# Batch and group normalisation of 16 images on one core: outputs beside the ring instead of in it, stored two images at a time

**Profiler page.** How to read it: one execution, slowest core, us unless ns; L and a number is a source line. 1 busy time by engine, 2 the same in 40 slices (tenths; PEclk the granted TensorE clock), 3 DMA queues, 4 the chain that set the end, 5 groups by cost and what they waited for, 6 DMA issues and landing times.

```text
span 1355.9 us, 13270 instructions
## 1 busy us (share of the span) xinstructions
PE 736.0 (54%) x2882; PEld 295.1 (22%) x2882; DVE 780.4 (58%) x1892; ACT 816.5 (60%) x950; POOL 547.1 (40%) x568
## 2 busy tenths in 40 slices
PE   0666345654556545466454664446645366535566
PEld 0222111221212222122111222112222122212222
DVE  7566554655546555466654665545765357555474
ACT  0775457654577545675456764567645576546766
POOL 0053344443444434454343543435434354334441
PEclk9987678876787767887667886778767787667888
DMA  9899999999999999999999999999999999999998
GB/s 378 344 404 398 421 392 394 391 394 419 390 396 388 393 420 403 397 389 396 420 392 398 399 403 413 393 396 389 397 420 388 392 384 398 389 421 389 401 416 338
DMA packets 135418, 536.99 MB, mean 396 GB/s; under 512 B 4336, under 2 KB 4336, under 8 KB 135408
## 3 DMA queue, kind: packets, MB, share of 16 engines
q1 hardware_dynamic: 69936, 276.83, 52.8%
q10 hardware_dynamic: 65472, 260.05, 47.4%
HBM read 268.44 MB, written 268.44 MB: 396 GB/s over the span
## 4 chain that ended last, share of the span: by engine, by line
DMA 58%; PE 17%; issue 9%; DVE 7%; ACT 6%; SPq 1%; DVEq 0%; ACTq 0%
DMA slots<-in_x_dram 33%; DMA out_dram<-slots 25%; PE flush L456 9%; ACT slots L376 5%; PE small_ps L420 3%; ACT fresh L373 1%; PE stay L452 1%; PE small_ps L430 1%; PE stay L453 1%; PE small_ps L431 1%; DVE stats L511 1%; DVE dev L556 1%; DVE by_image L541 1%; DVE spread L530 1%; DVE dev L528 1%
## 5 line engine op out<-in xcount | busy, mean ns | idle before, releaser
L511 DVE BATCH_NORM_STATS2 stats<-slots 128x6 f32<-128x512 f32 x1024 | 630.7, 679 | 522.4 <-DMA slots<-in_x_dram 519.4
L376 ACT ACTIVATE slots<-slots,out_bias,out_scale 128x1024 f32<-128x1024 f32 x512 | 622.4, 1246 | 1.6 <-DVE out_bias L567 1.3
L349 POOL TENSOR_TENSOR sums<-fresh,sums 128x512 f32<-128x512 f32 x360 | 459.5, 1276 | 333.5 <-ACT fresh L373 333.5
L456 PE MATMUL flush<-slots,weights 128*64 128x512 f32 x1536 | 441.8, 696 | 40.2 <-ACT fresh L373 39.0
L373 ACT ACTIVATE fresh<-flush,group_bias 128x512 f32<-128x512 f32 x360 | 247.6, 688 | 52.7 <-PE flush L456 52.7
L420 PE MATMUL small_ps<-spread,group_avg 128*128 128x64 f32 x64 | 21.8, 443 | 380.4 <-DVE spread L530 380.4
L388 ACT ACTIVATE by_image<-by_image,eps 128x16 f32<-128x16 f32 x32 | 9.8, 307 | 325.3 <-DVE by_image L534 324.5
L456 PEld LDWEIGHTS flush<-slots,weights 128*64 128x64 f32 x1536 | 128.6, 156 | 296.9 <-issue 149.9
L329 POOL COPY group_mean<-mean_now 128x16 f32 (+1 forms) x32 | 7.0, 220 | 448.4 <-DVE group_bias L547 448.4
L452 PE MATMUL stay<-slots,weights 128*64 128x512 f32 x512 | 139.1, 605 | 0.0
L453 PE MATMUL stay<-minus_mean,weights 128*64 128x512 f32 x512 | 138.1, 593 | 0.0
(11 more groups left out here) (54 smaller groups left out, 244.6 us busy)
## 6 DMA issues: line engine op xcount, KB each, us to landing
slots<-in_x_dram SPq DMA_DIRECT2D x127, 2048.0 KB, 14.2
out_dram<-slots ACTq DMA_DIRECT2D x124, 2048.0 KB, 14.7
out_dram<-slots SPq DMA_DIRECT2D x16, 512.0 KB, 5.0
slots<-in_x_dram SPq DMA_DIRECT2D x4, 512.0 KB, 6.9
```

Source lines behind the costliest of these rows:

```text
L349: pool.tensor_tensor(into, fresh[:, k % FRESH_BUFS, :], into, ALU.add).then_inc(added, 1)
L376: nc.scalar.activation(out_in_ring(u, i), image_in_ring(u, i), ACT.Identity, bias=out_bias[:, u % 2, i:i + 1], scale=out_scale[:, u % 2, i ...
L456: nc.tensor.matmul(into, weight, source, start=True, stop=True).then_inc(image_summed, 1)
L511: last = V.bn_stats(stats[:, u % 2, k * BLOCK_STATS:(k + 1) * BLOCK_STATS], source)
```

**Starting point.**

| what | value |
|---|---|
| time, median of 3 runs | 1353.27 us (1345.78 to 1357.33) |
| the profiled execution's own time | 1357.61 us |
| its span | 1355.9 us |
| mean granted TensorE clock | 0.762 |
| busy: PE, DVE, ACT, POOL | 736.0, 780.4, 816.5, 547.1 us (54%, 58%, 60%, 40%) |
| moved by DMA | 536.99 MB, mean 396 GB/s |
| loads of 2048 KB: issue to landing, median | 14.2 us (x127) |
| stores of 2048 KB: issue to landing, median | 14.7 us (x124) |

**Reference program.**

```python
x = normal(16, 64, 256, 256)            # B, C, W, H, float32

def _gn(v, G=32, eps=1e-5):
    B_, C_, H_, W_ = v.shape
    g = v.reshape(B_, G, C_ // G, H_, W_)
    m = jnp.mean(g, axis=(2, 3, 4), keepdims=True)
    s = jnp.var(g, axis=(2, 3, 4), keepdims=True)
    return ((g - m) / jnp.sqrt(s + eps)).reshape(v.shape)

def _L0_conv_ref(x):
    EPS = 0.001
    x1 = x.sum(axis=1)
    m = x1 != 0
    mf = m.astype(x.dtype)
    n = mf.sum(axis=(1, 2))
    Nmax = n.max()
    pad = Nmax - n
    total = (B * Nmax).astype(x.dtype)
    ...
    mean = sum_c / total
    ...
    inv = 1.0 / jnp.sqrt(var + EPS)
    xn = x * inv[None, :, None, None]
    out = jnp.where(m[:, None, :, :], xn, x)
    ...
    return out

out = x + _L0_conv_ref(_gn(x))
```

**Patch.** Outputs no longer overwrite the input. They go to eight image places beside the ring (four places of two images each, `OUT_PLACES`), and are stored two images (1 MB) at a time. ScalarE waits for the earlier store from an output place before it writes there. A ring tile is free for the next load when its outputs are made and TensorE has summed its images (`tile_free`), whether or not anything has been stored. ScalarE makes an image's output before it takes that image's sum, not after. In the last unit the outputs of the first fourteen images go to the ring places of the unit before it, whose inputs are no longer needed, and those of the last two to the first output place; so the last unit's order of sums is the plain one, and the final counts come after all its outputs are made.

```diff
--- before.py
+++ after.py
@@ -18,6 +18,7 @@
 HALVES = 2
 TILE_IMAGES = 4
 RING = 8
+STORE_IMAGES = 2
 PLACES = 10
 FRESH_BUFS = 3
 FLUSH_BANKS = 3
@@ -68,13 +69,12 @@
-    APART = TILE_IMAGES
-    def sum_order(u):
-        return list(range(B)) if u < LAST else list(range(APART, B)) + list(range(APART))
-    def flush_order(u):
-        return [i for i in sum_order(u) if i in flushed]
+    OUT_PLACES = (PLACES - RING) * TILE_IMAGES // STORE_IMAGES
+    UNIT_STORES = B // STORE_IMAGES
+    USES = UNIT_STORES // OUT_PLACES
+    ASIDE = B - 2
+    assert UNIT_STORES % OUT_PLACES == 0 and (B - ASIDE) * N * 4 == B * BLK and B - ASIDE <= STORE_IMAGES
     x_rows, out_rows = (t.rearrange("b c w h -> b (c w h)").rearrange("b (u p n) -> u p b n", u=UNITS, p=P) for t in (x, out))
@@ -134,9 +134,8 @@
         mask = held[:, 0:HALF // 2].bitcast(U8).rearrange("p (a n) -> p a n", a=HALVES)
-        APART_PLACE, NOT_ZERO = RING, RING + 1
-        not_zero = slots[:, NOT_ZERO * TILE_N:NOT_ZERO * TILE_N + B * BLK // 4].bitcast(U8).rearrange(
-            "p (k n) -> p k n", k=B)
+        NOT_ZERO = (LAST - 1) % LAP * B + ASIDE
+        not_zero = slots[:, NOT_ZERO * N:NOT_ZERO * N + B * BLK // 4].bitcast(U8).rearrange("p (k n) -> p k n", k=B)
         first_g = held[:, 6144:6144 + UNITS * B]
         first_work = held[:, 6656:6656 + UNITS * B]
         tile_sums = held[:, 7168:7168 + UNITS * HALVES]
@@ -155,7 +154,7 @@
         consts_ready = sem("consts_ready")
         matrices_ready = sem("matrices_ready")
         loaded = [sem(f"loaded{i}") for i in range(RING)]
-        stored = [sem(f"stored{i}") for i in range(RING)]
+        stored = [sem(f"stored{i}") for i in range(OUT_PLACES)]
         summed = sem("summed")
         dve_step = sem("dve_step")
         small_in = sem("small_in")
@@ -170,6 +169,7 @@
         added = sem("added")
         compared = sem("compared")
         out_ready = sem("out_ready")
+        tile_free = sem("tile_free")
         counted = sem("counted")
         flag_ready = sem("flag_ready")
         last_loaded = [sem(f"last_loaded{i}") for i in range(TILE_IMAGES)]
@@ -207,8 +207,16 @@
         def triples(u):
             return stats[:, u % 2, :].rearrange("p (i f t) -> p i f t", i=B, t=TRIPLE)
-        def out_in_ring(u, i):
-            return in_place(APART_PLACE)[:, i, :] if u == LAST and i < APART else image_in_ring(u, i)
+        def out_places(k):
+            at = RING * TILE_N + k * STORE_IMAGES * N
+            return slots[:, at:at + STORE_IMAGES * N].rearrange("p (i n) -> p i n", i=STORE_IMAGES)
+        def out_place(u, i):
+            if u < LAST:
+                return out_places(i // STORE_IMAGES % OUT_PLACES)[:, i % STORE_IMAGES, :]
+            return out_places(0)[:, i - ASIDE, :] if i >= ASIDE else image_in_ring(LAST - 1, i)
         def in_turn(value, it, by_unit):
@@ -219,10 +227,10 @@
         def wait_for_sum(engine, u, i, it=None):
-            engine.wait_ge(image_summed, in_turn((u * B + sum_order(u).index(i) + 1) * BLOCKS, it, B * BLOCKS))
+            engine.wait_ge(image_summed, in_turn((u * B + i + 1) * BLOCKS, it, B * BLOCKS))
         def bank_of(u, i):
-            return flush[(u * ADDS + flush_order(u).index(i)) % FLUSH_BANKS][:, :]
+            return flush[(u * ADDS + flushed.index(i)) % FLUSH_BANKS][:, :]
         def taken_with(u, i):
             return u * len(flushed) + flushed.index(i) + 1
@@ -233,11 +241,11 @@
             if u < LAST:
                 engine.wait_ge(taken, in_turn(taken_with(u, i), it, ADDS))
             else:
-                engine.wait_ge(compared, flush_order(u).index(i) + 1)
+                engine.wait_ge(compared, flushed.index(i) + 1)
         def wait_for_all_stores(engine):
-            for j in range(TILES - RING, TILES - UNIT_TILES):
-                engine.wait_ge(stored[j % RING], 16 * (j // RING + 1))
+            for k in range(OUT_PLACES):
+                engine.wait_ge(stored[k], 16 * LAST * USES)
             engine.wait_ge(last_stored, 16 * B)
         block = ctx.enter_context(nc.Block())
@@ -245,9 +253,14 @@
         @block.sync
         def _(sp):
+            def wait_for_place(j, it=None):
+                sp.wait_ge(tile_free, in_turn(j - RING + 1, it, UNIT_TILES))
             def load(j, it=None):
                 if j >= RING:
-                    sp.wait_ge(stored[j % RING], 16 * (j // RING) if it is None else it * 16 + 16 * (j // RING))
+                    wait_for_place(j, it)
                 sp.dma_start(in_ring(j), in_dram(x_rows, j, it)).then_inc(loaded[j % RING], 16)
             for j in range(RING):
@@ -257,14 +270,14 @@
                     load(j, it)
             for j in range(TILES - RING, TILES - 1):
                 load(j)
-            sp.wait_ge(stored[(TILES - 1) % RING], 16 * ((TILES - 1) // RING))
+            wait_for_place(TILES - 1)
             for i in range(TILE_IMAGES):
                 sp.dma_start(in_ring(TILES - 1)[:, i, :], in_dram(x_rows, TILES - 1)[:, i, :]).then_inc(last_loaded[i], 16)
             for i in range(B):
                 sp.wait_ge(out_ready, LAST * B + i + 1)
-                sp.dma_start(out_rows[LAST, :, i, :], out_in_ring(LAST, i)).then_inc(last_stored, 16)
+                sp.dma_start(out_rows[LAST, :, i, :], out_place(LAST, i)).then_inc(last_stored, 16)
             sp.wait_ge(flag_ready, 1)
             any_left_out = sp.value_load(left_out[0:1, 0:1], min_val=0, max_val=B * W * H)
@@ -333,7 +346,7 @@
                 if u:
                     wait_for_sum(pool, u - 1, 0, it)
                 parts = [list(range(w * EVERY, (w + 1) * EVERY)) for w in range(WEIGHT_PARTS)]
-                for part in sorted(parts, key=lambda part: sum_order(u).index(part[0])):
+                for part in sorted(parts, key=lambda part: part[0]):
                     if u < LAST:
                         weigh(u, part[0], EVERY, pair_sum[:, :]).then_inc(weights_ready, 1)
                     else:
@@ -373,14 +386,30 @@
                 nc.scalar.activation(into, bank_of(u, i), ACT.Identity, bias=group_bias[:, u % 2, i:i + 1]).then_inc(taken, 1)
             def put_out(u, i):
-                nc.scalar.activation(out_in_ring(u, i), image_in_ring(u, i), ACT.Identity, bias=out_bias[:, u % 2, i:i + 1],
+                nc.scalar.activation(out_place(u, i), image_in_ring(u, i), ACT.Identity, bias=out_bias[:, u % 2, i:i + 1],
                                      scale=out_scale[:, u % 2, i:i + 1]).then_inc(out_ready, 1)
-            def store(u, t, it):
-                j = u * UNIT_TILES + t
-                act.wait_ge(out_ready, in_turn((j + 1) * TILE_IMAGES, it, B))
-                act.dma_start(in_dram(out_rows, j, it), in_ring(j)).then_inc(stored[j % RING], 16)
+            def wait_for_out_places(u, k, it):
+                n = u * UNIT_STORES + k
+                if n >= OUT_PLACES:
+                    act.wait_ge(stored[k % OUT_PLACES], in_turn(16 * (n // OUT_PLACES), it, 16 * USES))
+            def store(u, k, it):
+                act.wait_ge(out_ready, in_turn(u * B + (k + 1) * STORE_IMAGES, it, B))
+                at = slice(k * STORE_IMAGES, (k + 1) * STORE_IMAGES)
+                if it is None:
+                    into = out_rows[u, :, at, :]
+                else:
+                    into = out_rows[bass.ds(it * LAP + u, 1), :, at, :].rearrange("o p i n -> (o p) i n")
+                act.dma_start(into, out_places(k % OUT_PLACES)).then_inc(stored[k % OUT_PLACES], 16)
+            def free(u, t, it):
+                wait_for_sum(act, u, (t + 1) * TILE_IMAGES - 1, it)
+                act.sem_inc(tile_free, 1)
             def unit(u, it=None):
@@ -389,16 +418,24 @@
                 act.wait_ge(small_out, in_turn(u * SMALLS + 4, it, SMALLS))
                 nc.scalar.activation(bn_std, bn_var_ps, ACT.Sqrt, bias=eps[:, 1:2]).then_inc(sqrt_out, 1)
                 act.wait_ge(scale_ready, in_turn((u + 1) * 2, it, 2))
+                if u == LAST:
+                    wait_for_sum(act, LAST - 1, B - 1)
                 for i in range(B):
-                    if u < LAST or i >= APART:
+                    if u < LAST and i % STORE_IMAGES == 0:
+                        wait_for_out_places(u, i // STORE_IMAGES, it)
+                    if u == LAST and i == ASIDE:
+                        act.wait_ge(stored[0], 16 * LAST * USES)
+                    put_out(u, i)
+                    if u < LAST and i in flushed:
                         wait_for_sum(act, u, i, it)
-                    if u < LAST and i in flushed:
                         take(u, i, it)
-                    put_out(u, i)
+                    if u < LAST and i and i % STORE_IMAGES == 0:
+                        store(u, i // STORE_IMAGES - 1, it)
                     if u < LAST and i and i % TILE_IMAGES == 0:
-                        store(u, i // TILE_IMAGES - 1, it)
+                        free(u, i // TILE_IMAGES - 1, it)
                 if u < LAST:
```

(12 more changed lines are left out.)

**Estimate beforehand.** The prediction took the DMA engines to bound the kernel where the change acts. Gaps near the ends (5.7 us) and one in five of the dips (some 10 us) were to go: 1353 - 5.7 - 10 = 1338 us, range 1302 to 1364 us.

**Effect.** New time over old: 0.9642, so faster.

The changed kernel takes 1304.38 us (median, 1302.51 to 1305.63), against 1353.67 us of the kernel before in the same rounds: a ratio of 0.9642, 95% interval 0.9598 to 0.9687, so 3.6% faster. The profiled execution spans 1301.9 us, 54.0 us less than before.

A forecast was written before the change was run, and what follows sets the result against it.

The forecast's parts named there:

- What bounds the kernel: Where the change acts, DMA engines, 9 tenths busy in nearly every slice; 13.8 us waits for a load are queueing.
- the dips' term: Slow stretches with busy engines, 1.7 us per unit, 52 us in 31 units; about one in five removed, some 10 us.
- The case in which nearly all of them go: In the 31 units, the change removes nearly all slow stretches with busy engines, and the kernel ends near 1300 us.
- the more even mix of loads and stores: Tiles freed up to 13 us sooner, loads not waiting for stores; if this removes one slow stretch in five, some 10 us.
- The ends: DMA share 0.81 from 40 to 60 us and from 1330 to 1340 us; 3.8 + 1.9 = 5.7 us to win.
- ScalarE's wait for an output place: ScalarE, with 124 more stores to issue, may wait; busy 60% of the span, off the path while DMA queues stay full.
- The way to the other side: Loads and stores always side by side make dips grow 60%, 31 us more: 1378 us; chance of over 1% slower 0.14.

**Why the prediction was wrong.**

The prediction said 1338 us, 15 us faster than the kernel before. The changed kernel took 1304.38 us, 49 us faster.

**The main cause.** Nine tenths of the 49 us come from splitting the stores. With nothing changed in the kernel before but that each 2 MB store went out as two of 1 MB, the first when its two images were made, it took 1309.54 us, a ratio of 0.9677 (0.962 to 0.9734) where the whole change has 0.9642 (0.9598 to 0.9687). With the two halves issued at the very time of the one store before, the ratio was 0.9765 (0.9725 to 0.9805). What is left beside the split stores, 0.35% by the ratios and within their intervals, is all the rest of the change together: places for the outputs, loads that wait for no store, ScalarE's new order and the new end. The time came out of DMA engines that were busy all along but moved fewer bytes than the 421 GB/s of the best stretches. Counted from the packets over nearly the whole span, that lost 66.7 us before, 35.4 with the stores split and issued at the same time, 28.3 with the first half early (in an execution 7.6 us over its median), and 11.2 in the changed kernel.

**What bounds the kernel: right.** The prediction said that the DMA engines set the time, and that VectorE's 519 us of waiting for loads were queueing, not a loop of latencies. With the stores split and nothing else changed VectorE still waited 472 us and the kernel was 3.2% faster. With the whole change, but 2 MB stores in two output places, it waited only 171 us and the kernel was 2.7% slower. The wait and the time have little to do with each other.

**The size of the dips' term: wrong, and this is the step that failed.** A dip is a stretch in which the DMA engines are busy but move well under 421 GB/s. The prediction read one dip per unit, put all dips at 52 us, and let the change remove one in five, 10 us, which made 1338 us. There were 66.7 us of lost rate, and 55.5 went, five in six. The share was a guess with no row behind it, and the dips were not all read: the unit whose dip the prediction used (291 and 317 GB/s from 602 to 608 us) has a second one 27 us later, of 330, 302 and 350 GB/s (the last figure of each line):

```profile
629.00:632.00 3.00, 3.00 (x16) 1.31 (x14) 1.30 (x3) 3.00 (x4) 1.45 (x2) 1.00 1.00 330
632.00:635.00 3.00, 2.73 (x14) 0.89 (x12) 3.00 (x6) 3.00 (x5) 2.14 (x3) 1.00 1.02 302
635.00:638.00 3.00, 3.00 (x14) 0.95 (x14) 1.57 (x3) 3.00 (x4) 1.45 (x2) 1.00 1.00 350
```

The case in which nearly all of them go was in the text, at about 1300 us, and that case is what happened; but it stood there as the far end, and for a reason that the runs don't bear out (next point). A slice of 421 GB/s next to slices of 390, with the DMA engines equally busy in both, was the sign that the full rate could be had.

**Why the dips should go: wrong part of the change.** The prediction freed a tile for its next load before its output was stored, and credited the more even mix of loads and stores that follows. With the loads waiting for stores again, and all else as in the changed kernel, it took 1307.77 us, ratio 0.9672 (0.9617 to 0.9726), which the intervals don't tell from the whole change. Freeing the tile early does what the prediction said to the mix: the microseconds with one queue alone fell from 348 to 105 by it, and the lost time from 19.0 to 11.2 us. About half of these 7.8 us are given back at the ends. With the tiles freed early but stores of four images in two output places the kernel took 1396.48 us, so freeing the tiles early was no gain by itself; whether the size of the stores or the two places did the harm, no run separates.

**The ends: wrong.** 5.7 us were to come from gaps of the DMA engines near both ends. The gap at 40 to 60 us did close, from a share of 0.81 to 1.00. But another opened ahead of the last unit, where the share fell to 0.46 from 1270 to 1280 us, 5.4 us of gap. Span less lost time was 1289.2 us before and 1290.7 us after: the ends brought nothing. Loads that run ahead of the stores are not the only reason for the new gap, as it is there with the loads waiting for stores too, 3.9 us of it:

```profile
1278.00:1283.00 5.00, 5.00 (x15) 1.91 (x16) 2.53 (x10) 3.08 (x4) 1.60 (x5) 0.54 0.23 93
```

**ScalarE's wait for an output place: right for this size, and a trap.** The prediction said that it stays off the path while the queues are full. ScalarE waited 214 us, and the rate was at 420 GB/s or more in 23 of 40 slices. With two places of 2 MB it waited 312 us, the stores' queue ran dry, and the kernel lost 2.7%.

**The way to the other side: did not come.** More loads and stores side by side were to make the dips grow by 60%. Stretches with both queues active ran at 420 GB/s in the changed kernel, and a copy with both always full at 421 to 422.

**What stays open.** Why a stretch with one queue alone can be slow, and why smaller stores cure it. It isn't the missing partner alone: a copy in strict turns, four transfers of 2 MB at a time and nothing computed, ran at 410 GB/s within a turn, while the kernel before fell to 291 and 317. It isn't the number of transfers alone either: splitting the loads in two brought 0.5%. The packets show where much of it lies. In the kernel before, loads ran alone for 128 us within 5 us of the issue of a store, that is, while a store had been issued and its bytes did not move yet, and there at a mean of 317 GB/s, which is 31.7 of the 66.7 us lost. In the 149 us in which they ran alone over 12 us after the last store's issue, the mean was 398 GB/s. Computing engines don't make that difference: where TensorE, VectorE and ScalarE were all busy, loads alone ran at 335 GB/s in the first case and at 405 in the second. With the stores split and issued at the same time the first case came to 97 us at 348 GB/s (16.8 us lost), and in the changed kernel to 38 us at 376 GB/s (4.1 us). This is where the slow stretches are, not yet why: no run here moves the issue of a store and nothing else.

**What to carry to other kernels.**

A DMA share of 1.0 is not the full rate: compare GB/s between slices with equal share, and take the bytes divided by the rate of the best slice as the time that can be had (here 537 MB at 421 GB/s, 1276 us). Before building a deeper buffer, try the same bytes in smaller stores, issued as soon as each part is made; here that was nine tenths of the gain for a few lines. If outputs get places of their own, four of 1 MB worked here and two of 2 MB did not, as the stores' queue ran dry while ScalarE waited.

**What the runs showed of the hardware that I had not expected.**

- Busy DMA engines moved 291 to 425 GB/s at a share of 1.0 to 1.04, within one kernel and with packets of the same 4 KB. From 653 to 656 us of the kernel before every 4 KB packet took 0.159 us; in the dip from 629 to 638 us the median packet of the loads still did, but an eighth of them took over 0.3 us, the longest 0.92.
- The size of the stores mattered and that of the loads hardly did: ratio 0.9765 against 0.9952 for the same split.
- Loads and stores side by side cost nothing: 421 to 422 GB/s in the copy with both queues always full, against 410 for either queue alone in the copy in turns.
- Loads that ran alone were slow just after a store had been issued on the other queue, before its bytes moved: 317 GB/s over 128 us of the kernel before, against 398 where no store had been issued for 12 us.
